# Windowed attention with a gated state-space mixture on one Trainium2 core: keys placed by DMA, output bias in a padding row, mixture in single operations

## The diff under test

Three edits are made in `attn1_phase`.

First, the key copy. DVE copies a pair's keys with one instruction of all 128 partitions into a staging tile; there are three (`STAGES = 3`), used in turn, and two of them are the memory of `aoT_hl`, which is free in that part of a step. SP then issues two DMAs from the stage, one for each half of 64 partitions, into `k4`. `scores` waits for the DMAs (`k4_moved`) instead of for the copy; `k4_copy` waits until the stage's last use has been moved, and for the first pair of a step also for the last `mix` of the step before; `ao_hi` of a step's first token block waits for the last three pairs' moves.

Second, the output bias. Row 16 of head 0 in `v` is set to one once and row 16 of `wo` to `bO`, so that the matmul with `wo` adds the bias; `add_bias` is gone.

Third, the mixture on POOL for token blocks 0 and 1: its five operations stand in five successive rounds (18 to 22, and 26 to 30), one behind each `normalise`. The statistics on DVE move from rounds 22 and 30 to rounds 24 and 32.

```diff
+            def move_keys(it, j):
+                r, use = place(it, j)
+                sp.wait_ge(k4_ready, it * PAIRS1 + j + 1)
+                for h in range(2):
+                    rows_ = slice(h * P // 2, (h + 1) * P // 2)
+                    sp.dma_start(k4[rows_, j, h].bitcast(F32), stage[r][rows_].bitcast(F32)).then_inc(k4_moved[r], 16)
+            for j in range(HELD):
+                move_keys(0, j)
             def body(it):
+                for j in range(HELD, PAIRS1):
+                    move_keys(it, j)
                 if not last_step(it):
                     load(it + 1)
+                    for j in range(HELD):
+                        move_keys(it + 1, j)
...
-            def add_bias(it, t):
-                if t == 0:
-                    pool.wait_ge(gate_done, it + 1)
-                link(nc.gpsimd.tensor_tensor(t1[:], gate[:, t], rows[:, 2], ALU.mult))
-                link(nc.gpsimd.tensor_tensor(y[:, t], y[:, t], t1[:], ALU.add))
...
+            mix = (mix_difference, mix_gated, mix_sum, mix_x1, mix_residual)
...
                     normalise(it, n)
-                    if n in (4, 7, 10, 13):
-                        add_bias(it, (n - 4) // 3)
-                    if n in (18, 26):
-                        mix(it, (n - 18) // 8)
-                    if n in (20, 28):
-                        mix_end(it, (n - 20) // 8)
+                    if n in range(18, 23) or n in range(26, 31):
+                        mix[(n - 18) % 8](it, (n - 18) // 8)
...
+                if t == 0:
+                    for j in range(PAIRS1 - STAGES, PAIRS1):
+                        r, use = place(it, j)
+                        act.wait_ge(k4_moved[r], (use + 1) * 32)
...
-            nc.vector.memset(v[:].rearrange("p t h e -> p (t h e)"), 0.0)
+            nc.vector.memset(v[:, :, 1:H1, DH1:ROWS], 0.0)
+            nc.vector.memset(v[:, :, 0, DH1 + 1:ROWS], 0.0)
+            nc.vector.memset(v[:, :, 0, DH1:DH1 + 1], 1.0)
...
             def k4_copy(it, j):
                 dve.wait_ge(k4_in_psum, it * PAIRS1 + j + 1)
                 after(dve, s_ready, it * NS)
-                nc.vector.tensor_copy(k4[0:P // 2, j, 0], k4_ps[j][0:P // 2])
-                nc.vector.tensor_copy(k4[P // 2:P, j, 1], k4_ps[j][P // 2:P]).then_inc(k4_ready, 1)
+                if j == 0:
+                    after(dve, mix_in_psum, it * T)
+                r, use = place(it, j)
+                after(dve, k4_moved[r], use * 32)
+                nc.vector.tensor_copy(stage[r], k4_ps[j]).then_inc(k4_ready, 1)
...
-                    if n in (22, 30):
-                        stats2_of(it, (n - 22) // 8)
+                    if n in (24, 32):
+                        stats2_of(it, (n - 24) // 8)
...
                 if n < PAIRS1:
                     pe.wait_ge(q4_ready, it * PAIRS1 + n + 1)
-                    pe.wait_ge(k4_ready, it * PAIRS1 + n + 1)
+                    r, use = place(it, n)
+                    pe.wait_ge(k4_moved[r], (use + 1) * 32)
...
+    wo[0, DH1] = bO
```

More of the change, by code:

```diff
@@ L1369, in attn1_phase @@
         cols = sb("cols", [P, 12])
-        rows = sb("rows", [P, 4, D])
+        rows = sb("rows", [P, 3, D])
         b1 = sb("b1", [P, MF])
@@ L1403, in attn1_phase @@
         aoT_hl = halves("aoT", [P, OC, P])
+        stage_own = sb("stage", [P, SEQ], F32R)
+        stage = [aoT_hl[0][:].rearrange("p g q -> p (g q)"), aoT_hl[1][:].rearrange("p g q -> p (g q)"), stage_own[:]]
+        STAGES = 3
         mixed = sb("mixed", [P, 2, D])
@@ L1450, in attn1_phase @@
         k4_ready = sem("k4_ready")
+        k4_moved = [sem(f"k4_moved{r}") for r in range(STAGES)]
         vg_in_psum = sem("vg_in_psum")
@@ L1504, in head_of, with place @@
             return 2 * j + h
+        def place(it, j):
+            return (it * PAIRS1 + j) % STAGES, (it * PAIRS1 + j) // STAGES
         def blocks_of(i):
@@ L1558, in residuals @@
                 for t in range(T):
-                    last = nc.gpsimd.tensor_tensor(xb[:, t], x_in[:, t], rows[:, 3], ALU.add)
+                    last = nc.gpsimd.tensor_tensor(xb[:, t], x_in[:, t], rows[:, 2], ALU.add)
                 for t in range(T):
@@ L1575, in normalise, with mix_difference, mix_gated, mix_sum @@
                 nc.gpsimd.tensor_tensor(p, p, inv[:, n % 4].unsqueeze(2).to_broadcast([P, 2, KB])[:, :, keys_of(i)], ALU.mult).then_inc(norm_ready, 1)
-            def mix(it, t):
+            def mix_difference(it, t):
                 pool.wait_ge(mix_copied, it * T + t + 1)
+                link(nc.gpsimd.tensor_tensor(t1[:], mixed[:, 1], mixed[:, 0], ALU.subtract))
+            def mix_gated(it, t):
+                if t == 0:
+                    pool.wait_ge(gate_done, it + 1)
+                link(nc.gpsimd.tensor_tensor(t1[:], gate[:, t], t1[:], ALU.mult))
+            def mix_sum(it, t):
+                link(nc.gpsimd.tensor_tensor(t1[:], t1[:], mixed[:, 0], ALU.add))
+            def mix_x1(it, t):
+                if t == 0:
+                    pool.wait_ge(xb_ready, it + 1)
+                    after(pool, h2T_in_psum, it * DC)
+                nc.gpsimd.tensor_tensor(x1[:, t], t1[:], y[:, t], ALU.add).then_inc(x1_done, 1)
+            def mix_residual(it, t):
+                pool.wait_ge(x1_done, it * T + t + 1)
                 if t == 0:
                     after(pool, stored, it * 16)
[L1583 to L1590, removed]
                 nc.gpsimd.tensor_tensor(res[:, t], x1[:, t], xb[:, t], ALU.add).then_inc(res_ready, 1)
+            mix = (mix_difference, mix_gated, mix_sum, mix_x1, mix_residual)
             inverse_deviations(0)
@@ L1608, in body @@
                 for t in (2, 3):
-                    mix(it, t)
-                    mix_end(it, t)
+                    for part in mix:
+                        part(it, t)
                 inverse_deviation2(it)
@@ L2769, in attn1_layout @@
         cols_d=np.concatenate([by_feature(ln1_g), by_feature(ln1_b), by_feature(bQ), by_feature(bK), by_feature(ln2_g), by_feature(ln2_b)], 1),
-        rows_d=np.broadcast_to(np.stack([bV, bg, bO, b2]), (P, 4, D)), b1_d=b1.reshape(MF, P).T, a_d=np.concatenate([A, A])[:, None],
+        rows_d=np.broadcast_to(np.stack([bV, bg, b2]), (P, 3, D)), b1_d=b1.reshape(MF, P).T, a_d=np.concatenate([A, A])[:, None],
         window_d=window, **common_tables())
```

## What the kernel has to compute

```python
h = layernorm(x) * ln1_g + ln1_b
q, k, v = heads(h @ WQ + bQ), heads(h @ WK + bK), heads(h @ WV + bV)   # 16 heads of 16
scores = q @ k.T / sqrt(16), kept where 0 <= i - j < 128
attn_out = (softmax(scores) @ v) @ WO + bO
s_t = A * s_(t-1) + (h @ Bw)_t                                         # 64 states
ssm_out = s @ Cw
g = sigmoid(h @ Wg + bg)
x1 = x + g * attn_out + (1 - g) * ssm_out
out = x1 + gelu(layernorm2(x1) @ W1 + b1) @ W2 + b2
```

## Where the time went without the edit

| | us |
|---|---|
| Time of the kernel, median of 3 runs (4868.36 to 4870.63) | 4868.71 |
| The profiled execution, its own time | 4830.12 |
| Span of the profiled execution, first to last instruction | 4828.2 |
| One step of the changed phase (3296.7 to 3409.3) | 112.6 |
| PE busy in that step | 101.36 |
| DVE, ACT, POOL busy in that step | 65.56, 71.94, 63.54 |

### Its profile

The page is one execution under the profiler, slowest core; times in us unless marked ns, Lnnn a source line. Parts: engine busy times, 40 slices in busy tenths (PEclk is TensorE's granted clock), DMA queues, the critical chain, the costliest instruction groups (busy, mean ns, idle before and its releaser), DMA issues. The chain is left out here.

```text
span 4828.2 us, 147864 instructions
## 1 busy us (share of the span) xinstructions
PE 4069.7 (84%) x60532; PEld 3223.2 (67%) x60628; DVE 3098.1 (64%) x7362; ACT 2455.8 (51%) x5553; POOL 2304.5 (48%) x2383
## 2 busy tenths in 40 slices
PE   3888888888888986888888589999999988999669
PEld 2676777677667775777777366666666666666568
DVE  3777777767677775677767555555555555555357
ACT  3555555555454542333323366666666666666436
POOL 4666566666665640000000355555555555555365
PEclk8999999999999998999999799999999999999759
DMA  2222222221222111000000100000000000000134
GB/s 84 54 49 60 63 48 51 65 60 47 51 69 50 46 43 49 27 18 26 18 27 13 61 10 10 10 10 10 10 10 10 10 18 10 10 10 6 62 133 139
DMA packets 152814, 188.09 MB, mean 39 GB/s; under 512 B 28254, under 2 KB 113377, under 8 KB 150753
## 3 DMA queue, kind: packets, MB, share of 16 engines
q1 hardware_dynamic: 145680, 162.05, 12.4%
q0 software_dynamic: 6480, 16.92, 1.0%
HBM read 68.48 MB, written 44.19 MB: 23 GB/s over the span
## 5 line engine op out<-in xcount | busy, mean ns | idle before, releaser
L1575 POOL TENSOR_TENSOR c_prob<-c_prob,c_inv 128x512 f32<-128x512 f32 (+1 forms) x512 | 477.3, 946 | 608.7 <-DVE c_inv L1844 599.1
L1658 ACT ACTIVATE c_prob<-c_s_ps,c_nmax 128x256 f32<-128x256 f32 (+1 forms) x1024 | 457.8, 462 | 228.7 <-DVE c_nmax L1839 226.7
L1839 DVE TENSOR_REDUCE c_nmax<-c_s_ps 128x2 f32<-128x512 f32 (+1 forms) x512 | 316.9, 620 | 272.6 <-PE c_s_ps L2048 268.3
L848 POOL TENSOR_TENSOR a_swap<-a_swap,a_sin 128x512 f32<-128x512 f32 x128 | 201.1, 1571 | 542.1 <-DMA a_swap<-a_raw 542.1
L2060 PE MATMUL c_t_ps<-c_ident,c_prob 128*128 128x128 f32 x1792 | 289.7, 278 | 76.5 <-POOL c_prob L1575 71.3
L212 POOL TENSOR_TENSOR b_var<-b_mv,b_eps 128x4 f32<-128x4 f32 x16 | 8.5, 532 | 693.0 <-DVE b_mv L304 692.9
L2060 PEld LDWEIGHTS c_t_ps<-c_ident,c_prob 128*128 128x128 f32 x1792 | 207.4, 141 | 177.8 <-POOL c_prob L1575 127.6
L889 ACT COPY a_raw<-a_w_ps 128x512 f32<-128x512 f32 x256 | 150.1, 586 | 339.8 <-PE a_w_ps L74 339.5
L1669 ACT COPY c_pT<-c_t_ps 128x512 f32<-128x512 f32 (+1 forms) x512 | 281.4, 550 | 57.2 <-PE c_ab_ps L2080 48.7
L1170 PE MATMUL a_w_ps<-a_mem,a_sT 64*32 64x65 f32 x14848 | 217.4, 226 | 95.9 <-issue 92.4
L2048 PE MATMUL c_s_ps<-c_k,c_q 128*128 128x512 f32 (+1 forms) x512 | 271.5, 530 | 5.2 <-ACT c_prob L1658 5.2
(11 more groups left out here) (405 smaller groups left out, 13686.5 us busy)
## 6 DMA issues: line engine op xcount, KB each, us to landing
a_swap<-a_raw SPq DMA_DIRECT2D x1024, 64.0 KB
d_xb<-sorted_rows SPq DMA_DIRECT2D x71, 130.0 KB
a_x_ln<-x SPq DMA_DIRECT2D x128, 64.0 KB, 2.1
a_acc<-x SPq DMA_DIRECT2D x64, 128.0 KB
after_attn<-a_acc SPq DMA_DIRECT2D x64, 128.0 KB, 2.4
b_x_in<-after_attn SPq DMA_DIRECT2D x16, 512.0 KB, 4.5
after_ffn<-b_acc SPq DMA_DIRECT2D x16, 512.0 KB, 3.2
c_x_in<-after_ffn SPq DMA_DIRECT2D x16, 512.0 KB, 4.6
```

The lines of the kernel that those rows point to most:

```text
L848: nc.gpsimd.tensor_tensor(q_sw, q_sw, table(sin), ALU.mult)
L1575: nc.gpsimd.tensor_tensor(p, p, inv[:, n % 4].unsqueeze(2).to_broadcast([P, 2, KB])[:, :, keys_of(i)], ALU.mult).then_inc(norm_ready, 1)
L1658: last = nc.scalar.activation(prob[:, n % 4, h, keys_of(i)], s_ps[:, n % 2, h, keys_of(i)], ACT.Exp, bias=nmax[:, n % 4, h:h + 1], accum_o ...
L1839: nc.vector.tensor_reduce(nmax[:, n % 4], s_ps[:, n % 2, :, keys_of(i)], AX.X, ALU.max, negate=True).then_inc(max_ready, 1)
```

## Timing with the edit

The kernel now needs 1.8% less time.

The changed kernel takes 4781.9 us (median of four runs, 4772.5 to 4784.8), the kernel before 4869.7 (four runs, 4868.4 to 4871.2): a ratio of 0.982, 95% interval 0.9805 to 0.9834, or 87.8 us less. The forecast was 4781. Two executions further down that lie far from all others (7324 us of load_after_move, 13353 us of quarter_moves) are left out of the medians.

A forecast was written before the change was run, and what follows sets the result against it. PE's waits for POOL's normalisation and the key copy bound the changed phase's step. 3.1 + 1.4 + 0.9 = 5.4 us a step, times 16 plus 1.5, is 87.9 us off 4868.71: 4781 us, range 4755 to 4834.

The forecast's parts named there:

- The keys: First eight rounds: five copies of 0.69 us saved, 3.45, less the new DMA wait, leaves 3.1 us a step.
- The bias: Round 8: POOL's first two bias operations hold PE's 1.43 us wait, 1.4 us a step; the other six give nothing.
- The mixture: Waits for POOL's normalisations: 0.9 us a step gained behind the second mixture; 0.92 behind the first swallowed by later exponentials.
- the waits behind the second mixture: PE's waits for normalisations there, 0.24 and 0.70 us, should go, since nothing else is late: 0.9 us a step.
- the rival of the lock: DVE's four operations beside POOL: one would speed up with less POOL work, 0.5 us a step, 8 us more; chance 0.10.
- The wait in round 23: PE's wait for exponentials behind DVE's normalisation, behind the first mixture, would grow to about 1.5 us.
- the rival of the late moves: Key DMAs take 5.06 us, so steps gain only 2.1 us: 35 us in all, 4834; chance 0.15.
- Ahead of the steps: Before the first step the chain has three copies more to save: 1.5 us taken, 2.1 at most.
- POOL's part swallowed: DVE and ACT waits in the same rounds absorb the 2.3 us from POOL: 51 us gained, 4818; chance 0.12.
- a single copy of 1.37 us: The 128-partition key copy takes both halves' time and moves come on top: pair 7 0.4 us late, 4838; chance 0.05.
- SP's issue slots: DMA issues on SP delay pair 7's scores, decisive from 1.36 us a slot; at 2.03, 4964 us; chance 0.08.
- The offset: The median of runs lies 38.6 us above the profiled execution; the difference was carried over unchanged into the forecast.

The follow-up runs named there:

- load_after_move: The full change, but the load of the next sequence waits until pair 7's move has landed; 4773.4 us, ratio to the kernel before 0.9789 to 0.9852.
- quarter_moves: The full change with four DMAs of 32 partitions for each pair instead of two of 64; 4894.0 us, ratio to the kernel before 1.004 to 1.008.
- no_move: The full change without the DMAs, the copy going straight to one head's place in the keys' tile; 4764.6 us, ratio to the kernel before 0.9756 to 0.9818.
- six_ops_back: The full change with six POOL operations of 128x256 put back where the bias of blocks 1 to 3 stood; 4776.9 us, ratio 0.9793 to 0.9861.
- after: The kernel with the full change, against the kernel before; 4781.9 us, ratio 0.9805 to 0.9834.

## Review

### Why the prediction was right

**The keys** (3.1 forecast, 3.1 measured): all links held, as the rows above show: the copy's 0.69, a pair each 1.52, 3.0 from copy to scores, 0.5 us of wait at pair 7. By no_move the gain without the move is 13.2 - 9.5 = 3.7, a little more than the 3.45 of the five copies. SP's order cost nothing else: the load still lands some 6 us ahead of its first reader.

**The bias** (1.4; measured 1.5): the wait of 1.43 us is gone, but by six_ops_back only 1.05 of the sum may lie there; 0.45 came from operations that I had priced at nothing. That the sum was met is in part luck.

**The mixture** (0.9; measured 0.9 to 1.0): right in size by luck, wrong in place. I had taken the waits behind the second mixture, 0.24 and 0.70 us, as the gain, and the one behind the first as swallowed. The second gave some 0.4 net, since after waits there for ACT's copies instead:

```profile
3325.34 0.63 PE L2092 MATMUL c_t_ps<-c_ident,c_prob 128*128 128x128 f32 x4 [0.21 <-ACT c_pT L1691]
3327.39 0.63 PE L2092 MATMUL c_t_ps<-c_ident,c_prob 128*128 128x128 f32 x4 [0.86 <-ACT c_pT L1691]
```

The other 0.5 came behind the first, by the DVE block that ran 0.5 us shorter beside a quieter POOL. That was the rival of the lock, to which I gave 0.10 and 8 us on top of my sum. What it forecast occurred, at its size; what I had put in its place was about as much too large, and the two errors cancelled. The wait in round 23, which I expected to grow to 1.5 us, is 1.2.

**The sum.** The common step gained 5.6 us, where I said 5.4. Two terms that I had small took and gave, not in equal parts. The late moves took: 14 steps gained 4.8 in the mean, so that the rival of the late moves, with 0.15 a rare whole, is in fact an occasional part of the case itself, 0.9 us a step or some 12 in all, and a third of the bigger ones is the clock behind them. Ahead of the steps came more than I said: the first scores of the phase start 4.2 us earlier behind the first load of its constants, of which 1.1 us lie ahead of the first transposes, which no edit touches; the three kernels with the old copies and a part of the change start theirs 1.2 us earlier too, so some 3.0 us are the keys'. The pairs of the first step give 0.7 more. I had said 1.5 and at most 2.1; why it is more I have not followed up. Inside the phase the gain was thus 83.2 us, 4.7 below the forecast. That the time gained 87.8, where I said 87.9, is luck beyond this: executions of after alone lie 12 us apart.

**The rivals** POOL's part swallowed and a single copy of 1.37 us are out by the same rows. SP's issue slots didn't decide at 0.55 us, but by quarter_moves the margin was narrower than I had it.

**The offset.** Of the 38.6 us between the profiled execution and the median, which I took as it is, 11 to 33 can lie in the untouched end of the program, as above. Carrying them over came out right, where comparing profile with profile would have shown 50.8 us of gain instead of 87.8.

### What to carry to other kernels

Price an edit in a chain by its period: five copies of 0.69 us in a row gave their whole sum, because nothing else in the chain was late, and a DMA put behind them cost only what its last one added. Before believing that an engine's operation off the path is free, look at what runs beside it: mixture operations taken away from beside an untouched DVE line sped that line up by half a microsecond. Once a DMA of some 3 us lies on the path with nothing to spare, what else is in the queues (the store, the load, perhaps fetches of instructions) comes through to the matmuls, and the stall can cost more than itself by the clock behind it. And look at the clock of each step before taking a difference of means for the edit's: 18 of 56 steps with the old copies ran in part at the lower level.

### What the runs showed of the hardware

A DMA between two places of SBUF landed 2.0 us (64 KB, 32 partitions), 2.3 to 2.4 us (128 KB, 64 partitions) and 2.3 us (256 KB, 128 partitions) behind its issue, in the median: between these sizes the size hardly counts, the count of issues does, at 0.55 to 0.63 us each on SP.

A DVE operation of 128x256 (TENSOR_SCALAR in float32) took 0.40 us alone and 0.70 to 1.20 beside operations of POOL, which took their 0.73 to 1.04 us; four of them took 3.4 or 2.9 us by what POOL ran.

A stall of PE of 2.6 us was followed by some 4 us with a mean granted clock of 0.70, in which a 512-column scores matmul took 0.99 us instead of 0.58; waits of 0.5 us in the common steps were followed by a clock of 1.00. With four waits of up to 0.9 us in the rounds ahead (the old copies), both came: a clock of 1.00 in 38 of 56 steps and a fall to the lower level in 18.
